# Graph steps one token group earlier, ranks of group 0 before group 1's transposes

## The diff under test

The output of the graph is no longer copied by eight DMAs into `gadd`, but selected by four matmuls with slices of the identity (`gnn_down`) into PSUM, from where VectorE adds it. Most steps of the graph chain are issued one token group earlier on their engines. The ranks of group 0 are computed before the transposes of group 1, and the places of group 0 before the moments of group 2. The largest absolute value of W2 is taken in a step of its own, and the weight scales come before the mix.

```diff
--- before.py
+++ after.py
@@ -198,7 +198,6 @@
         member = sb("member", [P, NG])
         gsc = sb("gsc", [P, 4])
         gb2r = sb("gb2r", [1, NG * D])
-        gadd = sb("gadd", [NODES, B, D])
 
 
 
@@ -252,7 +251,7 @@
         w1_in = sem("w1_in")
         w2_in = sem("w2_in")
         b2_in = sem("b2_in")
-        gadd_in = sem("gadd_in")
+        gadd_done = sem("gadd_done")
         zeroed = sem("zeroed")
         ranks_consts = sem("ranks_consts")
         consts = sem("consts")
@@ -331,6 +330,9 @@
         def hidden_bank(n):
             return bank[n // 2 % 4][:, (n % 2) * 256:(n % 2) * 256 + HALF * P]
 
+        def pair_bank(j):
+            return bank[2 + j // 2][0:NODES, (j % 2) * 256:(j % 2) * 256 + HALF * D]
         def graph_bank(k):
             return bank[3 if k < 4 else 0][:, (k % 4) * P:(k % 4 + 1) * P] if k < 8 else bank[2][:, 256 + (k - 8) * P:256 + (k - 7) * P]
 
@@ -409,11 +411,6 @@
             sp.wait_ge(filled, 2)
             sp.dma_start(pool[E * CAP:E * CAP + UNIT, :].rearrange("(p a) w -> p (a w)", p=P), fill[:, :]
                          ).then_inc(padded, 16)
-            sp.wait_ge(gout_ready, 1)
-            for b in range(B):
-                p0 = SLOT * (b % BPH)
-                sp.dma_start(gadd[:, b, :], gout[p0:p0 + NODES, b // BPH, :]).then_inc(gadd_in, 16)
-
             sp.wait_ge(table_ready, 1)
             sp.dma_start(b2_all[:, :], b2.rearrange("(o e) d -> o (e d)", o=1).to_broadcast([P, E * D])).then_inc(b2_in, 16)
 
@@ -668,6 +665,9 @@
                     weight_parts()
                     root(g)
                 first_norm(g)
+                if g == 2:
+                    gnn_roots()
+                    fusion_exp()
                 copy_tokens(g, 0)
                 if g == 0:
                     root(1)
@@ -677,10 +677,7 @@
                 first_part(g)
                 if g + 2 < LAST:
                     root(g + 2)
-                if g == 2:
-                    gnn_roots()
-                    fusion_exp()
-                if g == 5:
+                if g == 4:
                     gnn_hidden()
                     fold()
             act.wait_ge(gates_in, 1)
@@ -866,9 +863,12 @@
                      gout_ready)
 
             def gnn_add():
-                ve.wait_ge(gadd_in, 16 * B)
+                ve.wait_ge(gadd_done, 1)
                 ve.wait_ge(x_in[LAST], 16)
-                after(ve.tensor_tensor(res[0:NODES, LAST], res[0:NODES, LAST], gadd[:, :, :], ALU.add))
+                for j in range(BPH):
+                    to = res[0:NODES, LAST, j:B:BPH]
+                    ins = ve.tensor_tensor(to, to, pair_bank(j).rearrange("p (h d) -> p h d", h=HALF), ALU.add)
+                after(ins)
 
 
             def stat(g, b):
@@ -942,10 +942,12 @@
 
             def weight_maxima():
                 ve.wait_ge(folded, 1)
+                ve.tensor_reduce(wmax[:, 1:2], b1T[:, :], AX_X, ALU.max, apply_absolute_value=True)
+                tell(ve.tensor_reduce(wmax[:, 0:1], w1f[:, :], AX_X, ALU.max, apply_absolute_value=True), wmax_ready)
+            def second_maximum():
                 ve.wait_ge(w2_in, 16 * E // 2)
-                ve.tensor_reduce(wmax[:, 0:1], w1f[:, :], AX_X, ALU.max, apply_absolute_value=True)
-                ve.tensor_reduce(wmax[:, 1:2], b1T[:, :], AX_X, ALU.max, apply_absolute_value=True)
-                tell(ve.tensor_reduce(wmax[:, 2:3], w2f[:, :], AX_X, ALU.max, apply_absolute_value=True), wmax_ready)
+                after(ve.tensor_reduce(wmax[:, 2:3], w2f[:, :], AX_X, ALU.max, apply_absolute_value=True))
 
             def weight_top():
 
@@ -1016,10 +1018,14 @@
                     ins = meanwhile()
                 if ins is not None:
                     after(ins)
+                if g == 0:
+                    second_part(g)
+                    places(g)
                 if g + 2 < LAST:
                     both_moments(g + 2)
-                second_part(g)
-                places(g)
+                if g > 0:
+                    second_part(g)
+                    places(g)
                 if g + 2 < LAST:
                     both_norms(g + 2)
                 if g == 0:
@@ -1028,20 +1034,22 @@
                 if g == 1:
                     fusion_max()
                     gnn_degrees()
-                if g == 2:
                     gnn_finish()
                     gnn_scale()
+                if g == 2:
+                    gnn_transposed()
                 if g == 3:
-                    gnn_transposed()
-                if g == 4:
                     hidden_bias()
                     gnn_inputs()
-                if g == LAST - 1:
+                if g == 4:
+                    second_maximum()
+                if g == 5:
                     gnn_support()
                     weight_maxima()
-                    gnn_mix()
+                if g == LAST - 1:
                     weight_top()
                     weight_scales()
+                    gnn_mix()
                     gnn_add()
                     all_stats(LAST)
                     both_moments(LAST)
@@ -1227,6 +1235,13 @@
                     if k % 4 == 3 or k == K - 1:
                         mm.then_inc(go_done, 1)
 
+            def gnn_down():
+                pe.wait_ge(gout_ready, 1)
+                for j in range(BPH):
+                    mm = pe.matmul(pair_bank(j), ident[:, SLOT * j:SLOT * j + NODES], gout[:, :, :], start=True, stop=True)
+                mm.then_inc(gadd_done, 1)
             def turn_tokens(g, h):
 
                 if g > 0:
@@ -1280,11 +1295,13 @@
             for g in range(NS):
                 if g == LAST:
                     ranks(g - 1)
-                    gnn_last()
                     weight_top()
+                    gnn_down()
+                if g == 1:
+                    ranks(g - 1)
                 turn_tokens(g, 0)
                 turn_tokens(g, 1)
-                if 0 < g < LAST:
+                if 1 < g < LAST:
                     ranks(g - 1)
                 if g == 0:
                     pe.wait_ge(router_in, 32)
@@ -1293,18 +1310,20 @@
                     pe.wait_ge(small_in, 16 * 4)
                     pe.wait_ge(zeroed, 3)
                     pe.transpose(bank[3][:, 0:P], stage[:, :], ident[:, :]).then_inc(stage_T, 1)
+                if g == 2:
+                    gnn_turn()
                 if g == 3:
-                    gnn_turn()
-                if g == 4:
                     gnn_first()
                     pe.wait_ge(w1_in, 16)
                     pe.wait_ge(cols_ready, 1)
                     folded_bias()
-                if g == 5:
+                if g == 4:
                     pe.wait_ge(gw_in, 16 * 6)
                     gnn_hidden()
+                if g == 5:
+                    gnn_second()
                 if g == LAST - 1:
-                    gnn_second()
+                    gnn_last()
             ranks(LAST)
```

## The computation

```python
# graph network, over 5 fixed groups of the first 25 nodes of each of the 8 batches
h = relu(norm_adj @ (layernorm(x)_g @ W1[g]) + b1[g])      # 128 -> 256
out_g = relu(norm_adj @ (h @ W2[g]) + b2[g])               # 256 -> 128
fused[:, idx] += softmax(fusion_w)[g] * out_g
x = x + fused
# experts, on t = layernorm(x)
probs = softmax(t @ Wr + br); top_p, top_idx = top_k(probs, 2); weights = top_p / sum(top_p)
xn = layernorm(t)
y_e = gelu((xn * ln_g[e] + ln_b[e]) @ W1[e] + b1[e]) @ W2[e] + b2[e]     # 128 -> 512 -> 128
x = x + sum over the two experts of weights * y_e
```

## Where the time went without the edit

| | |
|---|---|
| median of 3 runs | 434.65 us (429.82 to 435.21) |
| profiled execution | 432.6 us, span 430.7 us |
| TensorE matmul busy | 296.7 us (69%) |
| VectorE busy | 334.1 us (78%) |
| ScalarE busy | 291.4 us (68%) |
| GpSimd busy | 284.2 us (66%) |

### Its profile

How to read it: one execution, slowest core, us unless ns; L and a number is a source line. 1 busy time by engine, 2 the same in 40 slices (tenths; PEclk the granted TensorE clock), 3 DMA queues, 4 the chain that set the end, 5 groups by cost and what they waited for, 6 DMA issues and landing times.

```text
span 430.7 us, 9772 instructions
## 1 busy us (share of the span) xinstructions
PE 296.7 (69%) x2442; PEld 250.5 (58%) x2443; DVE 334.1 (78%) x901; ACT 291.4 (68%) x607; POOL 284.2 (66%) x302
## 2 busy tenths in 40 slices
PE   0564264999497506138779899999999999996000
PEld 0452253898295304027668788888988988985000
DVE  6666947806049759729688889999999999998995
ACT  2574394536930078039588989989999989989660
POOL 2015677777777778776777667777777777786600
PEclk9999999955757555559899999999999999999555
DMA  6899111111111111164554344444444444459989
GB/s 181 217 299 310 40 51 50 54 46 49 55 51 49 58 51 44 49 147 106 125 112 100 82 92 103 98 92 98 92 98 98 98 98 98 92 80 321 337 238 292
DMA packets 101953, 51.16 MB, mean 119 GB/s; under 512 B 64332, under 2 KB 96538, under 8 KB 101926
## 3 DMA queue, kind: packets, MB, share of 16 engines
q1 hardware_dynamic: 93286, 33.99, 33.2%
q0 software_dynamic: 8640, 16.87, 13.2%
HBM read 19.18 MB, written 23.14 MB: 98 GB/s over the span
## 4 chain that ended last, share of the span: by engine, by line
SPq 44%; DVE 19%; PE 17%; issue 9%; DMA 6%; ACT 3%; POOL 0%; POOLq 0%; ACTq 0%; DVEq 0%
SPq L451 21%; SPq L437 10%; SPq L462 8%; PE bank L1239 4%; PE hidden L1248 3%; DVE stats L877 3%; PE hidden L1267 3%; PE hidden L1217 2%; DMA kept<-pool 2%; PE hidden L1206 2%; PE hidden L1226 2%; PE hidden L1225 1%; SPq L472 1%; DMA picked<-shared,kept 1%; DMA rows<-picked 1%
## 5 line engine op out<-in xcount | busy, mean ns | idle before, releaser
L583 POOL DMA_INDIRECT picked<-shared,kept x142 | 148.2, 1044 | 52.3 <-issue 45.9
L533 POOL DMA_INDIRECT pool<-rows,pos x128 | 131.8, 1029 | 64.3 <-issue 36.6
L1333 PE MATMUL hidden<-shared,w1p 128*128 128x256 f16 x852 | 109.2, 276 | 15.9 <-DMA shared<-pool 14.5
L1351 PE MATMUL bank<-w2p,shared 128*128 x568 | 106.6, 274 | 2.0 <-DVE shared L1114 2.0
L1333 PEld LDWEIGHTS hidden<-shared,w1p 128*128 x852 | 80.7, 99 | 33.6 <-issue 23.0
L1356 PE MATMUL bank<-w2p,shared 128*128 x568 | 90.8, 220 | 0.0
L699 ACT ACTIVATE hidden<-hidden,b1T,scl 128x256 f32<-128x256 f32 x142 | 70.5, 533 | 18.4 <-PE hidden L1333 17.4
L699 ACT ACTIVATE shared<-hidden,b1T,scl 128x256 f32<-128x256 f32 x142 | 72.4, 567 | 0.0
L1239 PE MATMUL bank<-ident,xt 128*128 128x128 f32 x64 | 22.8, 460 | 58.1 <-ACT xt L625 58.1
L1351 PEld LDWEIGHTS bank<-w2p,shared 128*128 128x128 f16 x568 | 55.9, 98 | 8.4 <-issue 2.7
L1356 PEld LDWEIGHTS bank<-w2p,shared 128*128 128x128 f16 x568 | 55.7, 98 | 2.5 <-issue 0.4
(11 more groups left out here) (212 smaller groups left out, 375.4 us busy)
## 6 DMA issues: line engine op xcount, KB each, us to landing
res<-in_x_dram SPq DMA_DIRECT2D x8, 512.0 KB, 6.1
rows<-picked SPq DMA_DIRECT2D x8, 512.0 KB, 7.9
out_dram<-res SPq DMA_DIRECT2D x16, 256.0 KB, 4.3
picked<-shared,kept POOLq DMA_INDIRECT x142
w1f<-in_L_ffn_W_dram SPq DMA_DIRECT2D x1, 2048.0 KB, 12.2
w2f<-in_L_ffn_W_dram SPq DMA_DIRECT2D x4, 512.0 KB, 10.6
pool<-rows,pos POOLq DMA_INDIRECT x128, 2.4
w1f<-picked SPq DMA_DIRECT2D x4, 512.0 KB, 6.0
```

Of the source, the lines that this page charges most:

```text
L533: po.indirect_dma_start(pool, bass.IndirectOffsetOnAxis(ap=pos[:, g, b, which:which + 1], axis=0), rows[:, g, b, :], None).then_inc(landed ...
L583: po.indirect_dma_start(picked, bass.IndirectOffsetOnAxis(ap=kept[:, n, a:a + 1], axis=0), ob[:, n, a, :], None, bounds_check=2 * N - 1, o ...
L1333: mm = pe.matmul(o, w1p[:, bass.ds(w + (2 * c + wa) * P, P)], bT[:, k, xa, :], start=(m == 0), stop=(m == 2))
L1351: return pe.matmul(o[:, a * UNIT:(a + 1) * UNIT], hp[:, n % 3, 0, s], w2p[:, bass.ds(w + 2 * c * P, 2 * P)], start=(c == 0 and a == 0), st ...
```

## Expected

The first unit load was taken to wait for GpSimd's sends and VectorE's table; of 4.8 us gained on the first send about 1.5 survive, the table stays near 184, the gate moves -1 to -1.5 us: 433.2 us, between 428 and 437.5.

## Timing with the edit

The edit saved 0.63% of the run time.

The changed kernel takes 428.16 us (median of 20 runs, 425.94 to 430.74), the kernel before 430.87 us in the same series (20 runs, 427.41 to 435.21). The ratio is 0.9937, with a 95% interval of 0.9914 to 0.9959: 2.7 us less, and between 1.8 and 3.7 us less by the interval. The 434.65 us shown above was the median of three runs and lay high. The profiled execution took 426.62 us, its span is 424.9 us. A ratio here leaves out executions more than 1.5% above the fastest of their kernel, so it can differ from the quotient of the two medians by up to 0.4%.

The account below looks back on a forecast made before the run.

Parts of the forecast that it names:

- last early send: GpSimd's 112th send, last of the early groups: starts at 182.96 us, ends near 183.9, just before the first unit load.
- Two gates, nearly tied: Before the unit stream: the first load waits for GpSimd's sends, ending near 183.9 us, and VectorE's table, landing at 184.2.
- GpSimd's lead: Early sends on GpSimd: first send 4.8 us earlier through group 0's ranks first, of which about 1.5 us survive.
- Group 2's places: Early groups: worked out some 7 us later, just past when GpSimd wants them, as its logits slip behind the degrees.
- group 4's places: Early groups: ready about 113 us, behind hidden layer and fold of W1, while GpSimd asks at 112.
- ends near 184 as before: Table before the unit stream: the eight copies go, but the new order takes it back, so its end stays near 184.
- the graph's last matmuls: TensorE, ahead of group 6's ranks: claimed to start only 2 us earlier.
- the gap's 3.7 us: Graph output's way to the table: forecast had the eight copies from 147.74 and their landing, 7.5 us, go.
- the order's loss: Chain to the table: mixing comes after the weight scales, group 6's ranks after the graph's last matmuls; no separate size given.

## Review

### Why the prediction was right in direction and too small in size

The forecast was about 1.5 us less, to 433.2 us. Measured were 428.16 us, 2.7 us less than before by the ratio (1.8 to 3.7 us). Within 2% was right. The absolute number stood on 434.65 us, a median of three that the longer series puts at 430.87; beside that one, 433.2 would have been a loss. And the forecast's own steps did not add up to 1.5 us: it let the first load wait for the later of the table and the last early send, and with the table near 184 as before, the load would have stayed near 185.3 us however early the sends were. That the sign and the rough size came out was in part luck.

**The main cause.** The graph's output now reaches the tokens over TensorE, by four matmuls with slices of the identity and an addition from PSUM, 3.76 us instead of 7.5 us over eight DMAs. It lies on the chain to the unit table, behind which the stream of 71 units starts: the table is ready at 181.4 instead of 184.1 us, the first load is issued at 182.70 instead of 185.46. The new route alone, in the kernel before, took 2.3 us off (ratio 0.9946), nearly what the whole change did (0.9937). The whole change with the DMAs put back took 432.94 us, 2.4 us more than before and some 5 us more than with the new route. The 3.76 us are not the route's alone: in the kernel before with nothing but the new route it was 4.85 us, because the matmuls for the weight scales stood ahead of it on TensorE; with the scales moved ahead of the mix and the DMAs kept it was 7.41 us.

**Two gates, nearly tied: seen in profiles, not borne out by the times.** The forecast said that the first load waits for the table and for GpSimd's last early send, and that the graph chain alone could gain nothing past the sends. With group 0's ranks and places put back to their old position in the changed kernel (the move of group 0 undone), the table was ready at 180.06 us, and the load waited for the landing of a send until 184.2; the time was 1.7 us higher by the ratios, with intervals that overlap. But the new route alone, with the sends where they were, took 2.3 us off, so the sends did not bind as said. With group 0's ranks and places moved forward and nothing else, the last early send came 4.4 us earlier and the kernel became slower (ratio 1.0108, 1.0058 to 1.0157): the sends alone gain nothing. The Trainium skill, "DMA: Bandwidth & Descriptors", section "Anatomy of one DMA — SWDGE (gpsimd) path", puts a fixed cost of about 2.0 us on a DMA, most of it the receipt of the write. The sends of the kernel before come near it (2.4 us median to landing). The two sends that were seen to hold the load, in the kernel with the new route alone and in the one without the move of group 0, took 3.2 and 4.0 us to land, while 512 KB of bias, whose load is issued as soon as the table is ready, were being loaded beside them.

**GpSimd's lead: right at its start, then too small.** With group 0's ranks first, the first send was forecast 4.8 us earlier and came 4.8 us earlier. The forecast let stalls eat 3.3 us of that. Group 2's places came 6.6 us later, as forecast, yet just in time; group 4's places stalled GpSimd by 1.76 us, and the last early send was still 4.0 us ahead. Group 4's places had been put near 113 us and were ready at 111.1.

**The step that failed: the table "ends near 184 as before".** It ended at 181.4 us. The forecast rested on the graph's last matmuls starting only 2 us earlier. They started 7.8 us earlier (123.99 against 131.81 us): the two layers before them had moved further up than I worked out. The new order did take most of it back, as the forecast had it: the ranks of group 6 stand behind those matmuls and the weight scales ahead of the mix, so that the mix's last reduction starts 0.8 us later than before. 6.2 of the 7.8 us were left when the matmuls ended (138.50 against 144.72), as their first ones ran at a granted clock of 0.88 in the kernel before (131 to 135 us) and at 0.50 in the changed one. 7.1 us went to the order. Only the gap's 3.7 us remained: 0.8 later, 3.7 shorter, together 2.8 us earlier at the addition (152.37 against 155.21). The sum was short because the order's loss was set against a head start that was too small, and so cancelled the route's gain on paper.

**The earlier graph steps.** They seem to make up for what the move of group 0 costs, and for nothing else. The new route and the move of group 0, with the graph steps where they were, took 431.3 us, no gain (ratio 1.0006), 3 us more than the whole change. Beside the move of group 0 and the old route the steps gained some 2 us (1.0108 to 1.0056, with intervals that overlap), and beside the new route without the move of group 0 none (0.9946 to 0.9977). The steps by themselves were not run. The move of group 0 changes its sign with what stands beside it: alone it costs 1.1% (1.0108), in the whole change it gains about 0.4% (0.9977 without it, 0.9937 with it).

**What stays open.** With the new route alone, the one profiled execution shows the load held back to 185.77 us by the sends, and yet the time of its twelve executions fell by 2.3 us against the kernel before, by the ratio. Its typical gate was not seen. Nor does a profile explain the 2.5 to 6.8 us that the move of group 0 cost alone; its table was 0.7 us late in the fastest of its executions. And the path from the first load to the time is argued, not shown: the table and the first load are 2.8 us earlier in one profile of each kernel, and the time fell by 2.7 us, but the stream of units behind the load took between 194.2 and 200.4 us in the profiled executions, for reasons that stay open.

### What to carry to other kernels

When two chains release the same step, change them together or measure them together: computing group 0's ranks first made the kernel 1.1% slower alone and about 0.4% faster beside the new route and the earlier graph steps. A copy of 25 rows per batch to other partitions costs one issue per DMA plus a landing, 7.5 us here for eight (0.66 to 0.87 us per issue, 2.2 us for the landing); if the data are wanted by VectorE next, a few matmuls with slices of the identity bring them in half of that, 3.76 us here at a granted clock of 0.50, provided that nothing stands ahead of them on TensorE. And before moving steps forward, follow what then stands behind them on the same engine: 7.8 us of head start became 0.8 us of delay behind one reordered rank step and the scales. Work that filled a wait for free, as the scales did during the DMAs, costs its full time once it is moved ahead.

### What the runs showed of the hardware

The 64 folding matmuls took 10.5 to 11.2 us in six of the eight profiled executions and 13.65 us in the two others, for the same work. Windows for the folding line in the kernel before (span of the window, its length, PE and PEld busy with counts, granted clock, DMA share, GB/s):

```profile
84.00:86.00 2.00, 2.00 (x20) 2.00 (x20) 1.00 0.10 33
87.00:94.00 7.00, 7.00 (x34) 7.00 (x34) 0.50 0.15 48
```

The pace falls with the clock: 10 matmuls per microsecond at a granted clock of 1.00 (2.4 GHz) up to 86 us, 5 per microsecond at 0.50 (1.2 GHz) from 87 us, after TensorE had been busy almost without a gap since 72.7 us. In the kernel with group 0's ranks first and the new route, however, all 64 ran at the slow pace, 4.7 per microsecond. The same line in that kernel:

```profile
86.00:100.00 14.00, 13.65 (x64) 13.73 (x64) 1.00 0.15 48
```

and in the kernel with the move of group 0 alone:

```profile
86.00:97.00 11.00, 10.55 (x64) 10.64 (x64) 0.67 0.16 50
```

The recorded clock is full where the pace is the half one, and 0.67 on average where the work was quicker. In the kernel with group 0's ranks first and the new route, the three of twelve executions with a mean recorded clock of 0.878 or more took 433.4 us in the median, the other nine 430.6. In the kernel before, timed beside it, the nine of 29 executions with 0.87 or more took 434.75 us, the other twenty 430.70. So executions whose record shows the higher clock were 3 to 4 us slower. The folding matmuls lost 3.1 us in the one of them that was profiled; that they account for the whole is not shown. The Trainium skill, "TensorE: Matmul & The Clock Gate", section "Part 1: The HAM clock gate (the "warmup" mystery)", says that the clock's trace events have been seen to be unreliable. These rows agree, and the pace of the matmuls is the better witness here.
